# Which of several waits an instruction carries itself: the waits of a graph-network kernel written in another order, and its empty semaphore increments taken out

## The edit

Every instruction stays where it is. Two things are edited in the helpers. First, the waits of a helper change places, so that the one that is to be satisfied last is written first, and is then carried by the instruction. Second, `alone` and its increments go; the wait that stood on an increment goes to the instruction behind it. DVE's program becomes 33 event-semaphore instructions shorter (353 to 320), POOL's 33 (68 to 35), SP's 66 (95 to 29); those of PE (444) and ACT (193) keep their number and swap what they wait for.

```diff
@@ sync: body
                     if on(i, GB):
                         sp.wait_ge(x2_done, i - GA)
-                    sp.sem_inc(alone, 1)
                     sp.dma_start(x_ring[:, k], x_v[i]).then_inc(x_loaded, 16)
...
@@ gpsimd: norm_scale
-                    if isinstance(i, int) and i > 0:
+                    pool.wait_ge(mv1_done, (i + 1) * C)
+                    if i > 0:
                         pool.wait_ge(h0_done, i * C)
-                    pool.wait_ge(mv1_done, (i + 1) * C)
-                    pool.sem_inc(alone, 1)
                     pool.tensor_scalar(ve1[:], mv1[:, :, 1], EPS, 0.25, ALU.add, ALU.mult).then_inc(eps1_done, 1)
...
@@ scalar: candidate (own_candidate, reset_gate, update_gate likewise)
+                    act.wait_ge(npre_done, through(i, s))
                     if steps_before(i, s):
                         act.wait_ge(h_done, before(i, s))
-                    act.wait_ge(npre_done, through(i, s))
                     act.activation(gn[:], npre[:], ACT.Tanh, bias=vecs[:, 2:3]).then_inc(gn_done, 1)
...
@@ vector: before_tanh (reset and keep likewise)
+                    dve.wait_ge(rv_done, through(i, s))
+                    dve.wait_ge(in_mm, through(i, s))
                     if steps_before(i, s):
                         dve.wait_ge(gn_done, before(i, s))
-                    dve.wait_ge(rv_done, through(i, s))
-                    dve.wait_ge(in_mm, through(i, s))
                     dve.tensor_tensor(npre[:], rv[:], IN[:], ALU.add).then_inc(npre_done, 1)
...
@@ vector: new_state
+                    dve.wait_ge(fresh_done, through(i, s))
+                    dve.wait_ge(kept_done, through(i, s))
                     if s == LAYERS - 1 and on(i, GA):
                         dve.wait_ge(g_turned, i - (GA - 1))
-                    dve.wait_ge(kept_done, through(i, s))
-                    dve.wait_ge(fresh_done, through(i, s))
...
@@ vector: scores
                     dve.wait_ge(fj_mm, i - (GB - 1))
-                    dve.sem_inc(alone, 1)
                     for c in range(C):
...
@@ vector: output
                     dve.reciprocal(rsum[:, k % 2], psums[:, k % 2]).then_inc(rsum_done, 1)
+                    dve.wait_ge(rsum_done, i - (GB - 1))
+                    dve.wait_ge(att_mm, (i - (GB - 1)) * C)
                     dve.wait_ge(stored, (i - (GB - 1)) * 16)
-                    dve.wait_ge(att_mm, (i - (GB - 1)) * C)
-                    dve.wait_ge(rsum_done, i - (GB - 1))
...
@@ tensor: from_state
+                    pe.wait_ge(lo_done[s], i - (s - 1 if s else -1))
+                    pe.wait_ge(hi_done[s], i - (s - 1 if s else -1))
...
-                    pe.wait_ge(hi_done[s], i - (s - 1 if s else -1))
-                    pe.wait_ge(lo_done[s], i - (s - 1 if s else -1))
                     if steps_before(i, s):
                         pe.wait_ge(used, before(i, s))
...
@@ tensor: project (turn_prob and attend likewise: prob_done and probT_done go first)
+                    if on(i, GB) and not gru_done(i):
+                        pe.wait_ge(out_done, (i - (GB - 1)) * C)
+                        pe.wait_ge(probT_done, (i - (GB - 1)) * C)
                     pe.wait_ge(h2T_done, i - (GA - 1))
-                    if on(i, GB) and not gru_done(i):
-                        pe.wait_ge(probT_done, (i - (GB - 1)) * C)
-                        pe.wait_ge(out_done, (i - (GB - 1)) * C)
```

More of the change, by code:

```diff
@@ L155, in graph_block @@
         x_loaded, adj_loaded, stored = sem("x_loaded"), sem("adj_loaded"), sem("stored")
-        alone = sem("alone")
         ident_zero, consts = sem("ident_zero"), sem("consts")
@@ L409, in own_candidate @@
                 if on(i, s):
+                    act.wait_ge(hn_mm, through(i, s))
                     if steps_before(i, s):
@@ L419, in reset_gate @@
                 if on(i, s):
+                    act.wait_ge(r_mm, through(i, s))
                     if steps_before(i, s):
@@ L429, in update_gate @@
                 if on(i, s):
+                    act.wait_ge(z_mm, through(i, s))
                     if steps_before(i, s):
@@ L691, in x_stats @@
                 if on(i, 0):
-                    if isinstance(i, int) and i > 0:
+                    dve.wait_ge(x_loaded, i * 16 + 16)
+                    if i > 0:
                         dve.wait_ge(mv1_done, i * C)
-                    dve.wait_ge(x_loaded, i * 16 + 16)
                     for c in range(C):
@@ L700, in x_mean @@
                 if on(i, 0):
-                    if isinstance(i, int) and i > 0:
+                    dve.wait_ge(st1_done, (i + 1) * C)
+                    if i > 0:
                         dve.wait_ge(mr1_done, i)
-                    dve.wait_ge(st1_done, (i + 1) * C)
-                    dve.sem_inc(alone, 1)
                     for c in range(C):
@@ L755, in reset @@
                 if on(i, s):
+                    dve.wait_ge(tr_done, through(i, s))
+                    dve.wait_ge(hnb_done, through(i, s))
                     if steps_before(i, s):
                         dve.wait_ge(npre_done, before(i, s))
-                    dve.wait_ge(tr_done, through(i, s))
-                    dve.wait_ge(hnb_done, through(i, s))
                     dve.scalar_tensor_tensor(out=rv[:], in0=tr[:], scalar=1.0, in1=hnb[:], op0=ALU.add,
@@ L774, in keep @@
                 if on(i, s):
+                    dve.wait_ge(tz_done, through(i, s))
                     if steps_before(i, s):
                         dve.wait_ge(h_done, before(i, s))
-                    dve.wait_ge(tz_done, through(i, s))
                     dve.scalar_tensor_tensor(out=kept[:], in0=tz[:], scalar=1.0, in1=hT[s][:], op0=ALU.add,
@@ L783, in renew @@
                 if on(i, s):
+                    dve.wait_ge(gn_done, through(i, s))
                     dve.wait_ge(tz_done, through(i, s))
-                    dve.wait_ge(gn_done, through(i, s))
                     dve.scalar_tensor_tensor(out=fresh[:], in0=tz[:], scalar=-1.0, in1=gn[:], op0=ALU.add,
@@ L1148, in from_neighbours @@
                     j, done = (0, r_mm) if acc is R else (1, z_mm) if acc is Z else (2, in_mm)
+                    pe.wait_ge(agg_lo_done, through(i, s))
                     if not on(i, s + 1):
                         pe.wait_ge(wi_lo_done[s], 1)
-                    pe.wait_ge(agg_lo_done, through(i, s))
                     if acc is IN and steps_before(i, s):
@@ L1220, in turn_prob @@
                 if on(i, GB):
+                    pe.wait_ge(prob_done, (i - GB) * C + (c + 1))
                     if c == 0:
@@ L1234, in attend @@
                 if on(i, GB):
+                    pe.wait_ge(probT_done, (i - GB) * C + (c + 1))
                     pe.wait_ge(hp_done, i - (GB - 1))
```

10 lines of the change are left out of this document (removed).

## The computation

```
h = relu(layernorm(x))
for i in range(3):                                   # gated graph network
    aggr = A^T @ (h @ weight[i])                     # A = adj != 0
    r = sigmoid(aggr @ w_ir.T + h @ w_hr.T + b)      # and z likewise
    n = tanh(aggr @ w_in.T + b + r * (h @ w_hn.T + b))
    h = (1 - z) * n + z * h
x = x + h
h = relu(layernorm(x)) @ W.T                         # graph attention
e = leaky_relu(f_i[:, None] + f_j[None, :], 0.2)     # f_i = h @ a1, f_j = h @ a2
x = x + softmax(where(adj > 0, e, -9e15)) @ h
```

## Where the time went without the edit

| | |
|---|---|
| three runs, median (lowest to highest) | 503.27 us (502.77 to 505.48) |
| the profiled execution | 503.9 us, of which its span is 502.1 us |
| PE busy | 460.3 us, 92% of the span |
| DVE busy | 441.2 us, 88% |
| ACT busy | 359.6 us, 72% |
| POOL busy | 140.5 us, 28% |
| granted TensorE clock, mean | 0.985 of full speed |

### Profiler output for the unedited kernel

The page is one execution under the profiler, slowest core; times in us unless marked ns, Lnnn a source line. Parts: engine busy times, 40 slices in busy tenths (PEclk is TensorE's granted clock), DMA queues, the critical chain, the costliest instruction groups (busy, mean ns, idle before and its releaser), DMA issues. The chain is left out here.

```text
span 502.1 us, 8215 instructions
## 1 busy us (share of the span) xinstructions
PE 460.3 (92%) x2547; PEld 375.1 (75%) x2547; DVE 441.2 (88%) x1087; ACT 359.6 (72%) x641; POOL 140.5 (28%) x170
## 2 busy tenths in 40 slices
PE   4799997999999999999999999999999999998575
PEld 2476776787878878887878878787888878786465
DVE  3768889999999999999999999899999999887844
ACT  3364765687959688796968778795968778676374
POOL 2114244332412233332312333232213333131500
PEclk9989999999999999999999999999999999999979
DMA  6620030110303030030303021030303000000001
GB/s 178 209 85 0 2 101 3 41 67 22 106 21 106 23 102 4 27 101 21 106 22 105 22 65 41 22 106 22 104 23 105 1 23 1 22 1 22 22 1 42
DMA packets 26746, 26.34 MB, mean 52 GB/s; under 512 B 840, under 2 KB 18512, under 8 KB 26704
## 3 DMA queue, kind: packets, MB, share of 16 engines
q1 hardware_dynamic: 26704, 25.83, 15.9%
HBM read 21.63 MB, written 4.19 MB: 51 GB/s over the span
## 5 line engine op out<-in xcount | busy, mean ns | idle before, releaser
L1122 PE MATMUL X<-A_ring,nat_hi 128*128 128x512 f32 x192 | 78.8, 411 | 2.2 <-DVE A_ring L712 2.0
L1122 PE MATMUL X<-A_ring,nat_lo 128*128 128x512 f32 x192 | 76.3, 398 | 0.0
L852 DVE SCALAR_TENSOR_TENSOR prob<-e 128x512 f32<-128x512 f32 x64 | 61.4, 959 | 13.8 <-ACT e L467 13.8
L1240 PE MATMUL G<-hp,probT 128*128 128x128 f32 x512 | 67.5, 275 | 0.7 <-issue 0.7
L285 POOL TENSOR_TENSOR hT_lo<-hT,hT_hi 128x512 fp32r<-128x512 f32 x19 | 25.4, 1334 | 150.5 <-ACT hT_hi L393 134.1
L1240 PEld LDWEIGHTS G<-hp,probT 128*128 128x128 f32 x512 | 63.2, 192 | 2.2 <-issue 0.9
L466 ACT ACTIVATE e<-g,nb 128x512 f32<-128x512 f32 x64 | 46.6, 729 | 5.8 <-DVE nb L845 5.8
L443 ACT ACTIVATE gn<-npre,vecs 128x512 f32<-128x512 f32 x48 | 34.6, 721 | 16.0 <-DVE npre L770 15.6
L467 ACT ACTIVATE e<-g,nb 128x512 f32<-128x512 f32 x64 | 45.9, 717 | 0.0
L1122 PEld LDWEIGHTS X<-A_ring,nat_hi 128*128 128x128 f32 x192 | 36.6, 191 | 11.3 <-issue 2.6
L473 ACT COPY probT<-G 128x512 f32<-128x512 f32 x64 | 37.4, 584 | 10.3 <-PE G L1229 10.2
(11 more groups left out here) (136 smaller groups left out, 1205.4 us busy)
## 6 DMA issues: line engine op xcount, KB each, us to landing
adj_raw<-in_adj SPq DMA_DIRECT2D x16, 1024.0 KB, 5.6
x_ring<-in_x SPq DMA_DIRECT2D x16, 256.0 KB, 2.9
out_x<-out_sb SPq DMA_DIRECT2D x16, 256.0 KB, 2.2
wih_in<-in_L_gnn_w_ih SPq DMA_DIRECT2D x1, 192.0 KB, 3.1
wl_in<-in_L_gnn_weight SPq DMA_DIRECT2D x1, 192.0 KB, 4.1
whh_in<-in_L_gnn_w_hh SPq DMA_DIRECT2D x1, 192.0 KB, 4.2
w_in<-in_L_gnn_W SPq DMA_DIRECT2D x1, 64.0 KB
vec_in<-in_L_gnn_b_ih SPq DMA_DIRECT2D x1, 1.5 KB
```

Of the source, the lines that this page charges most:

```text
L852: dve.scalar_tensor_tensor(out=prob[:, c], in0=e1[:, c % 2], scalar=1.0, in1=e2[:, c % 2], op0=ALU.mult, op1=ALU.max, accum_out=psums[:, k ...
L1122: mm = pe.matmul(X[:], part[s][:, c], A_ring[:, (k - s) % RING, c], start=(c == 0 and part is nat_hi), stop=(c == C - 1 and part is nat_lo))
L1240: mm = pe.matmul(G2[:, c * D:(c + 1) * D], probT[:, c % 2, j], hp[:, (k + 1) % 2, j, 0:D], start=(j == 0), stop=(j == C - 1))
```

## Timing with the edit

Faster: a run takes 0.77% less time than it did.

| | before | after |
|---|---|---|
| median (lowest to highest), nine runs each | 503.27 us (502.77 to 505.48) | 499.79 us (498.81 to 501.11) |
| the profiled execution, its span | 503.9, 502.1 us | 499.4, 497.6 us |
| from the span's start to the first projection | 87.23 us | 87.35 us |
| twelve periods | 342.21 us, 28.52 each | 338.45 us, 28.20 each |
| from the 13th projection to the end | 72.66 us | 71.83 us |

The ratio of after to before is 0.9923, 95% interval 0.9908 to 0.9937. The three stretches are cut at the starts of the projection (L1207 in before, L1193 in after). Nearly all that was gained lies in the twelve periods.

A forecast was written before the change was run, and what follows sets the result against it. A ring of out_sb, projection, PE's work and DVE's list bounds each period. Periods 3.5 + drain 1.4 + 0.2 + fill 0.7 = 5.8 us off 503.27 gives 497.5 us; own range 494 to 500, 8-in-10 range 492.5 to 501.0.

The forecast's parts named there:

- The periods: Twelve equal steps between fill and drain: shorter gaps on the out_sb–projection ring save 0.29 us each, 3.5 us in all.
- The four gaps: Waits ahead of hT, npre, out_sb and the projection shrink by 0.06, 0.05, 0.10 and 0.09 us a period.
- the two paths: From out_sb: DVE's list, gaining 0.30 us with the projection; or layer 0's hT and ACT's agg_hi cast, gaining 0.27.
- The upper bound: Most the periods could give, if PE became gapless: 12 x 0.77 = 9.2 us; for the fill, 2.2 us.
- The drain: After the last full step: 1.4 us gained on the last-ending chain, plus 0.2 us between 429.4 us and that chain.
- a single file, so there each wait counts: In the drain every shortened wait was taken to shorten the run; waits on its last chain sum to 1.4 us.
- The fill: Before the periods: about nine hT gaps, SP's increments and a few ACT and PE waits save 0.7 us.
- (a): Rival in the periods: another equally long path holds them, only 2.3 us remain, 501.0 us; chance 0.12.
- (b): Rival on POOL and DVE: the softmax piece runs before h2n, taking 0.67 not 1.45 us; 491.8 us; chance 0.10.
- (c): Rival on PE: weight loads lose their head start, 1.4 us a period onto PE, 509 us; chance 0.05.
- (d): Rival for all swaps: waits cost the same wherever they stand, so nothing changes, 503.3 us; chance 0.05.
- the figure of the Trainium skill that the prediction weighed: An increment costs about one cycle, making the drain 1.1 us instead of 1.4; the prediction stayed with the trace row.

The follow-up runs named there:

- the second profiles: Before and after each profiled once more, unchanged, one run each: 503.26 and 499.25 us.
- e6: Before with the waits swapped in the helper project (the projection) alone; 502.92 us, ratio 0.9978 to before.
- e5: Before with the waits swapped in DVE's new_state, before_tanh and output alone; 499.70 us, ratio 0.9903 to before.
- e9: After with POOL's h2n removed and its scale applied by ScalarE when copying the projection out; 489.63 us, ratio 0.9716 to before.
- e2: After with the helpers new_state, before_tanh, output and project put back to the old order; 503.68 us, ratio 0.9998 to before.
- e3: Before with only the empty increments on alone taken out, no waits swapped; 503.72 us, ratio 0.9996 to before.
- e4: After with an empty increment put between waits and work in new_state, before_tanh, output and project; 506.83 us, ratio 1.0056 to before.
- e1: Before with the waits swapped in new_state, before_tanh, output and project alone; 499.23 us, ratio 0.9899 to before.
- e8: After with POOL's h2n cut to 32 columns, most of the second norm left out; 487.02 us, ratio 0.9663 to before.
- e7: After with POOL's x2c and h2n made into one pass of four tensor_scalar operations; 500.32 us, ratio 0.9922 to before.

## Afterwards

### Why the prediction was right, and where its terms were off

**The periods** (3.5 us forecast): 342.21 - 338.45 = 3.76, and 342.14 - 338.72 = 3.42 between the second profiles. The four gaps fell to what was said. Inside the term the projection was put too high (0.05 and not 0.09, from e6) and DVE's three too low (0.25 and not 0.21, from e5; it lies between the two paths' 0.21 and 0.27). The two errors cancel, which is luck. The upper bound, PE's idle time of 0.82 a period, was too low: in e9 PE does the same work and the period is 1.06 shorter than in before.

**The drain** (1.4 + 0.2): 0.83 and 0.79. The prices of the single waits were right: three scores gained 0.15 us each by the timeline, from 0.19 to 0.04. The step that failed is "a single file, so there each wait counts". Of the drain's four steps, from projection to projection, the second gained 0.48 and the last 0.35, but the first took 23.28 in before and 23.30 in after, the third 8.09 and 8.07. In both of these POOL's h2n stands beside DVE's work. The first step, h2n and DVE's kept, in before and then in after:

```profile
448.21 1.04 POOL L308 TENSOR_TENSOR h2n<-x2c,rstd 128x512 f32<-128x512 f32 x1
449.13 0.69 DVE L778 SCALAR_TENSOR_TENSOR kept<-tz,hT 128x512 f32<-128x512 f32 x1 [0.89 <-ACT tz L435]
```
```profile
444.88 1.04 POOL L297 TENSOR_TENSOR h2n<-x2c,rstd 128x512 f32<-128x512 f32 x1 [0.45 <-POOL rstd L290]
445.31 1.16 DVE L766 SCALAR_TENSOR_TENSOR kept<-tz,hT 128x512 f32<-128x512 f32 x1 [0.75 <-ACT tz L424]
```

Kept ends 0.57 us behind h2n in before and 0.55 in after; in before it takes the usual time, in after it is held. H2n starts 0.45 us behind rstd in after, 0.15 in before. That goes with the empty increments: the five profiles without them and with h2n as in before (e2, e3, e4 and after twice) have 0.43 to 0.45 there and a kept of 0.94 to 1.16, the five with them (before twice, e1, e5, e6) 0.15 and 0.69 to 0.72. E1 and e3 part the two halves of the change: with the four swaps alone this step takes 23.00 (e5 the same), with nothing but the increments taken out 23.53 (23.52 in e2). So the swaps gain 0.28 there, and taking the increments out costs 0.25. Why h2n comes later without them stays open (in e8, where h2n is cut to 32 columns and does not read rstd, it starts 0.14 behind rstd without them).

The third step, h2n and DVE's top, in before and then in after:

```profile
476.12 1.04 POOL L308 TENSOR_TENSOR h2n<-x2c,rstd 128x512 f32<-128x512 f32 x1
476.74 0.45 DVE L839 TENSOR_TENSOR top<-hp,gmax 128x4 f32<-128x4 f32 x1
```
```profile
472.00 1.04 POOL L297 TENSOR_TENSOR h2n<-x2c,rstd 128x512 f32<-128x512 f32 x1
472.52 0.54 DVE L825 TENSOR_TENSOR top<-hp,gmax 128x4 f32<-128x4 f32 x1
```

Top takes 0.16 where h2n does not run beside it (at 458.00 in before). Here it ends 0.03 and 0.02 behind h2n, so nearly nothing comes through of what the scores gain ahead of it.

**The fill** (0.7): it came out 0.1 and 0.2 longer, not 0.7 shorter. The clock took 0.95 us of it; the term left out that the clock granted to PE may fall behind another stretch than before. Behind the hT of step 1 the price of the gaps held (0.15); whether the rest of the 0.7 is there is not shown. (The upper bound reckoned with a fill of 100 us; it is 87.)

**The sum**: 5.8 forecast, 4.5 and 4.0 between the spans, 3.5 between the medians. What is missing is 0.8 of the drain and 0.8 of the fill. The forecast of 497.5 was 2.3 us too low; the time lies in its own range, and the mechanism of the periods is the one forecast.

**The rivals.** (a), the period does not give, fell with the period. (b), the order of h2n and the softmax piece, did not happen, 0.14 us apart as before; its price was right, since e8 and e9 come to the same: the piece takes 0.7 there, and the period falls by 0.73 and 0.74. What the Trainium skill says of it (SBUF — State Buffer, "Who interferes with whom") is borne out where the two overlap from the start; that the second is blocked for the whole of the first does not seem to hold for POOL's short operations in e7, where DVE went on about 0.4 us into one of 0.87. (c), the lost head start of the weight loads, is there at one place, the projection, and costs 0.03 a period and not 1.4. (d) fell with e1. The increment's price, 0.14 over a carried wait, stands in e4 (0.18 against 0.04). By the figure of the Trainium skill that the prediction weighed (Advanced Engine Details and Errata, "DMA Bandwidth Details") e4's gaps would have been those of before, 0.09 to 0.14; the rows do not agree with it. That figure stands among those of the DMA engines, though, and what the rows price is an increment that stands alone in an engine's own queue, with a wait on it.

### What to carry over

Write the wait that is satisfied last where the instruction itself carries it, but look for gain only where instructions that wait for one another close a ring; four helpers made all of it here, and the rest nothing. Before polishing waits on such a ring, look on it for the instruction that takes longer than its like: one softmax piece, twice as long because another engine's pass ran beside it, was worth more than twice all the waits together, and a scale moved through the product removed it. In fill and drain a wait's price can be right and its gain still be lost, to a pass that blocks, or to the clock.

### What was not expected of the hardware

- PE's idle time in a row is less than what a stall costs. Matmuls of 0.40 us start 0.23 apart when nothing holds them; across the stall ahead of the projection 284.82 - 283.91 = 0.91 lie between two starts. The stall of 0.51 so costs 0.67, and the period without it is 27.5, as in e8 and e9, and not 28.20 - 0.51.
- A tensor_scalar of 128x128 on POOL with two scalars for each partition takes 0.79 to 0.88 us in the first, second and fourth operation of e7's periods, hardly less than a tensor_tensor of four times the size (1.04).
- The fall of the clock in the fill came at the same place in both profiles of after (80.4 and 79.9 us) and in neither of before; of the other kernels only e7 has one there (84.1).
